# Three rotating PSUM banks in place of two and a separate small one, and an earlier value product

**Profile.** The page is one execution under the profiler, slowest core; times in us unless marked ns, Lnnn a source line. Parts: engine busy times, 40 slices in busy tenths (PEclk is TensorE's granted clock), DMA queues, the critical chain, the costliest instruction groups (busy, mean ns, idle before and its releaser), DMA issues.

```text
span 1324.6 us, 23693 instructions
## 1 busy us (share of the span) xinstructions
PE 1245.1 (94%) x8625; PEld 1156.1 (87%) x8625; DVE 982.6 (74%) x2360; ACT 755.8 (57%) x1415; POOL 564.8 (43%) x548
## 2 busy tenths in 40 slices
PE   5999999999999999999999999995699999999997
PEld 4899899899998989989899898994599999999996
DVE  4677787877878778787787877865577777677774
ACT  5676766767667676676766767653143333334331
POOL 3333344443454434544345443433253364255342
PEclk9999999999999999999999999997799999999999
DMA  7776634536345353443534435340312331232200
GB/s 247 247 241 198 208 132 155 178 119 203 134 158 174 123 200 129 165 169 128 197 124 170 161 132 178 105 143 20 144 66 72 115 107 54 90 114 78 74 29 13
DMA packets 96964, 181.93 MB, mean 137 GB/s; under 512 B 8880, under 2 KB 76822, under 8 KB 96720
## 3 DMA queue, kind: packets, MB, share of 16 engines
q1 hardware_dynamic: 90704, 166.31, 37.2%
q0 software_dynamic: 6144, 14.09, 2.8%
HBM read 149.38 MB, written 33.82 MB: 138 GB/s over the span
## 4 chain that ended last, share of the span: by engine, by line
PE 59%; DVE 26%; ACT 8%; issue 4%; POOL 2%; DMA 1%; SPq 0%; POOLq 0%; DVEq 0%; ACTq 0%
DVE probs L767 6%; PE turn L981 5%; PE hps L1340 4%; PE hps L1341 4%; PE acc L1340 4%; PE hps L1342 4%; PE acc L1341 4%; PE acc L1342 4%; PE scores L927 4%; PE scores L929 4%; PE scores L928 4%; ACT probsT_hi L516 3%; DVE over L857 3%; PE outp L929 3%; PE outp L927 3%
## 5 line engine op out<-in xcount | busy, mean ns | idle before, releaser
L927 PE MATMUL outp<-ctx_hi,probsT_hi 128*128 128x256 f32 (+1 forms) x832 | 245.1, 295 | 0.0
L929 PE MATMUL outp<-ctx_hi,probsT_lo 128*128 128x256 f32 (+1 forms) x832 | 233.6, 281 | 0.0
L928 PE MATMUL outp<-ctx_lo,probsT_hi 128*128 128x256 f32 (+1 forms) x832 | 233.1, 280 | 0.0
L1254 ACT ACTIVATE hid_hi<-hid 128x512 fp32r<-128x512 f32 x128 | 81.0, 633 | 237.9 <-DVE hid L1302 237.9
L927 PE MATMUL scores<-ctxT_hi,qkT_hi 128*128 128x402 f32 x512 | 199.4, 389 | 4.6 <-DVE qkT_lo L655 2.5
L653 DVE TENSOR_TENSOR probsT_lo<-turn,probsT_hi 128x512 fp32r<-128x512 f32 (+1 forms) x256 | 149.9, 586 | 57.7 <-ACT probsT_hi L516 55.5
L928 PE MATMUL scores<-ctxT_lo,qkT_hi 128*128 128x402 f32 x512 | 178.1, 348 | 0.0
L929 PE MATMUL scores<-ctxT_hi,qkT_lo 128*128 128x402 f32 x512 | 178.0, 348 | 0.0
L516 ACT ACTIVATE probsT_hi<-turn 128x512 fp32r<-128x512 f32 (+1 forms) x256 | 131.3, 513 | 75.1 <-PE turn L981 66.1
L456 POOL TENSOR_TENSOR row<-ve,halves 128x1 f32<-128x1 f32 x64 | 35.9, 561 | 292.3 <-DVE ve L753 292.2
L1302 DVE TENSOR_SCALAR hid<-hps,room 128x512 f32<-128x512 f32 x128 | 95.7, 748 | 87.1 <-PE hps L1342 86.8
(11 more groups left out here) (160 smaller groups left out, 3235.3 us busy)
## 6 DMA issues: line engine op xcount, KB each, us to landing
mask_in<-in_mask_BxSxS_ik SPq DMA_DIRECT2D x64, 800.5 KB, 4.5
ctxT_lo_raw<-in_ctx_1024T SPq DMA_DIRECT2D x32, 804.0 KB, 7.4
room<-in_L_ffn_w SPq DMA_DIRECT2D x16, 1024.0 KB, 5.6
ctx_lo_raw<-in_ctx SPq DMA_DIRECT2D x16, 640.0 KB, 7.5
slots<-blank SPq DMA_DIRECT2D x8, 1040.0 KB, 9.4
rows<-slots SPq DMA_DIRECT2D x16, 520.0 KB, 3.4
room<-in_x SPq DMA_DIRECT2D x16, 512.0 KB, 9.2
ctx_lo_raw<-in_ctx SPq DMA_DIRECT2D x16, 512.0 KB
```

The source lines that it names most:

```text
L927: mm(out, w_hi, m_hi, start=first, stop=False)
L928: mm(out, w_hi, m_lo, start=False, stop=False)
L929: return mm(out, w_lo, m_hi, start=False, stop=last)
```

**Timings so far.**

- median of 3 runs: 1329.32 us (1329.22 to 1332.1)
- profiled execution, its own time: 1326.39 us
- its span in the trace: 1324.6 us
- TensorE (PE) matmul busy: 1245.1 us, 94%
- TensorE weight loads (PEld) busy: 1156.1 us, 87%
- VectorE (DVE) busy: 982.6 us, 74%
- ScalarE (ACT) busy: 755.8 us, 57%
- GpSimd (POOL) busy: 564.8 us, 43%
- granted TensorE clock, mean: 0.983

**Task.**

```python
x = x + layernorm(attention(layernorm(x), ctx, mask)) * ln_gamma + ln_beta   # 16 batches of 512 tokens, width 256, context of 1601
#   attention: Q = q @ Wq + bq; K = ctx @ Wk + bk; V = ctx @ Wv + bv
#              softmax(where(mask == 0, -inf, Q @ K.T / 16)) @ V
x = x + moe(layernorm(x))      # top-1 router, 8 experts of width 1024, capacity 1024 rows each
#   gates = softmax(xt @ wg); expert = argmax(gates); pos = place of the token within its expert (cumulative sum)
#   rows past the capacity are dropped; out = (relu(rows @ w1 + b1) @ w2 + b2) * gate
```

**Patch.** There are three `turn` banks and no `small` bank. Value, logits, placing sums and the biases of the setup become groups in the same rotation as the transposes, so that a group waits for the readers of the group three places ahead of it. Groups read by VectorE count on `turn_low`, those that ScalarE copies out on `turn_evac`. In TensorE's step the value product moves from behind the first four context blocks to a place directly behind the last transposes of the probabilities, ahead of the `xn` transposes. The order of instructions on ScalarE and VectorE stays as it was.

```diff
     if tile_ok(t - 1):
         out += [("probs", t - 1, c) for c in range(NC)]
+    if tile_ok(t - 2):
+        out.append(("value", t - 2, 0))
     if batch_ok(b):
         if r == 1:
             out += [("xn", b, 0), ("xn", b, 1)]
         if r == 2:
             out += [("qk", b, 0), ("qk", b, 1)]
+    if batch_ok(b - 2) and r == 3:
+        out.append(("places", b - 2, 0))
     if tile_ok(t - 3):
-        out.append(("xn2", t - 3, 0))
+        out += [("xn2", t - 3, 0), ("logits", t - 3, 0)]
     return out
...
-        turn = [ctx.enter_context(nc.psum_tensor(f"turn{n}", [P, CH], F32)) for n in range(2)]
+        turn = [ctx.enter_context(nc.psum_tensor(f"turn{n}", [P, CH], F32)) for n in range(BANKS)]
         outp = ctx.enter_context(nc.psum_tensor("outp", [P, CH], F32))
-        small = ctx.enter_context(nc.psum_tensor("small", [P, CH], F32))
...
                 n = TURN_NO[group]
-                before = TURNS[n - 2]
+                before = TURNS[n - BANKS]
...
+            def value_product(at):
+
+                t = at.t
+                if t == 2:
+                    pe.wait_ge(S["weights_in"], 32)
+                    pe.wait_ge(S["wv_lo_set"], 1)
+                pe.wait_ge(S["turn_low"], at.count(nth(SPLITS, ("attn", t - 2, 0), t)))
+                bank = turn_bank(at, ("value", t - 2, 0), t, 1)
+                for k in range(KT):
+                    last = three(bank[:, 0:D], attnT_hi[:, k, :], attnT_lo[:, k, :],
+                                 wv_hi[:, k, :], wv_lo[:, k, :], k == 0, k == KT - 1)
+                last.then_inc(S["turn_full"], 1)
...
                     if tile_ok(t - 1):
                         probs_turn(at, c)
+                if tile_ok(t - 2):
+                    value_product(at)
                 if batch_ok(b + 1) and r == 1:
                     xn_turn(at, 0)
                 if tile_ok(t - 1):
...
                     attend(at, 2, 4)
-                if tile_ok(t - 2):
-                    if t == 2:
-                        pe.wait_ge(S["weights_in"], 32)
-                        pe.wait_ge(S["wv_lo_set"], 1)
-                    pe.wait_ge(S["turn_low"], at.count(nth(SPLITS, ("attn", t - 2, 0), t)))
-                    small_free(at, ("value", t - 2), t)
-                    for k in range(KT):
-                        last = three(small[:, D:2 * D], attnT_hi[:, k, :], attnT_lo[:, k, :],
-                                     wv_hi[:, k, :], wv_lo[:, k, :], k == 0, k == KT - 1)
-                    last.then_inc(S["small_full"], 1)
...
-                    small_free(at, ("places", b - 1), t, QT)
+                    bank = turn_bank(at, ("places", b - 1, 0), t, QT)
...
-                    region = small[:, 32:32 + QT * EXPERTS]
+                    region = bank[:, 0:QT * EXPERTS]
...
-                    small_free(at, ("logits", t - 3), t)
+                    bank = turn_bank(at, ("logits", t - 3, 0), t, 1)
```

More of the change, by code:

```diff
@@ L135, in turn_groups @@
             out += [("qk", b, 0), ("qk", b, 1)]
+    if batch_ok(b - 2) and r == 3:
+        out.append(("places", b - 2, 0))
     if tile_ok(t - 3):
-        out.append(("xn2", t - 3, 0))
+        out += [("xn2", t - 3, 0), ("logits", t - 3, 0)]
     return out
-def small_groups(t):
-    out = []
-    if tile_ok(t - 2):
[L145 to L154, removed]
+BANKS = 3
+SETUP_TURNS = [("setup", 0, 0), ("setup", 0, 1), ("product", 0, 0), ("biases", 0, 0)]
+READ_BY_DVE = ("product", "biases", "probs", "attn", "xn", "qk", "value", "places")
+NOT_BY_ACT = ("biases", "value", "places")
 TURNS = SETUP_TURNS + [g for t in range(FIRST_STEP, LAST_STEP + 1) for g in turn_groups(t)]
 TURN_NO = {g: n for n, g in enumerate(TURNS)}
[L157 to L162, removed]
+SPLITS = {g: n for n, g in enumerate(g for g in TURNS if g[0] in READ_BY_DVE)}
+EVACS = {g: n for n, g in enumerate(g for g in TURNS if g[0] not in NOT_BY_ACT)}
 def nth(table, group, t0, per=1):
@@ L286, in attention @@
         scores = ctx.enter_context(nc.psum_tensor("scores", [P, NC, CH], F32))
-        turn = [ctx.enter_context(nc.psum_tensor(f"turn{n}", [P, CH], F32)) for n in range(2)]
+        turn = [ctx.enter_context(nc.psum_tensor(f"turn{n}", [P, CH], F32)) for n in range(BANKS)]
         outp = ctx.enter_context(nc.psum_tensor("outp", [P, CH], F32))
-        small = ctx.enter_context(nc.psum_tensor("small", [P, CH], F32))
         S = {}
         for name in ("consts wqk_in weights_in wv_hi_set wv_lo_set bcast_in blank_set blanks_out "
-                     "turn_full turn_evac turn_low small_full small_read logits_read setup_done "
+                     "turn_full turn_evac turn_low setup_done "
                      "x_in0 x_in1 ctxT_in0 ctxT_in1 ctx_in0 ctx_in1 ctx_in2 mask_in xres_in0 xres_in1 xres_in2 xres_in3 "
@@ L366, in step @@
                     if t == -1:
-                        sp.wait_ge(S["small_full"], 1)
+                        sp.wait_ge(S["turn_full"], TURN_NO[("biases", 0, 0)] + 1)
                     if tile_ok(t):
@@ L476, in step @@
                     if t == FIRST_STEP + 2:
-                        pool.wait_ge(S["small_read"], 1)
+                        pool.wait_ge(S["turn_low"], SPLITS[("biases", 0, 0)] + 1)
                     xk = xb[(b + 1) % 2]
@@ L536, in qk_high @@
                 g = ("qk", at.batch + 1, m)
-                evac(at, g, at.t, QT, qkT_hi[(at.batch + 1) % 2][:, m, :], turn[TURN_NO[g] % 2][:],
+                evac(at, g, at.t, QT, qkT_hi[(at.batch + 1) % 2][:, m, :], turn[TURN_NO[g] % BANKS][:],
                      func=ACT.Identity, bias=qbias[:, m:m + 1])
@@ L562, in probs_high @@
                 g = ("probs", t - 1, c)
-                bank = turn[TURN_NO[g] % 2]
+                bank = turn[TURN_NO[g] % BANKS]
                 if c < NC - 1:
@@ L573, in step @@
                     g = ("attn", t - 2, 0)
-                    evac(at, g, t, 1, attnT_hi[:].rearrange("p k q -> p (k q)"), turn[TURN_NO[g] % 2][:, 0:KT * P])
+                    evac(at, g, t, 1, attnT_hi[:].rearrange("p k q -> p (k q)"), turn[TURN_NO[g] % BANKS][:, 0:KT * P])
                 for c in range(NC):
@@ L589, in step @@
                         g = ("xn", b + 1, k)
-                        evac(at, g, t, QT, xnT_hi[:, k, :], turn[TURN_NO[g] % 2][:])
+                        evac(at, g, t, QT, xnT_hi[:, k, :], turn[TURN_NO[g] % BANKS][:])
                 if batch_ok(b + 1) and r == 2:
@@ L610, in step @@
                     g = ("xn2", t - 3, 0)
-                    evac(at, g, t, 1, xn2T[:].rearrange("p k q -> p (k q)"), turn[TURN_NO[g] % 2][:, 0:KT * P])
+                    evac(at, g, t, 1, xn2T[:].rearrange("p k q -> p (k q)"), turn[TURN_NO[g] % BANKS][:, 0:KT * P])
                 if batch_ok(b + 1) and r == 0 and t > FIRST_STEP:
@@ L626, in step @@
                 if tile_ok(t - 3):
-                    act.wait_ge(S["small_full"], at.count(nth(SMALL_NO, ("logits", t - 3), t)))
+                    g = ("logits", t - 3, 0)
                     if (t - 3) % QT == 0 and t - 3 > 0:
                         act.wait_ge(S["below_set"], at.count(lambda t: (t - 3) // QT))
-                    a.activation(logits[:, (t - 3) % QT, :], small[:, 0:EXPERTS], ACT.Copy) \
-                        .then_inc(S["logits_read"], 1)
+                    evac(at, g, t, 1, logits[:, (t - 3) % QT, :], turn[TURN_NO[g] % BANKS][:, 0:EXPERTS])
             for n, dst in enumerate((wq_t, wk_t, mqk_hi)):
@@ L636, in _ @@
                 act.wait_ge(S["turn_full"], n + 1)
-                a.activation(dst[:].rearrange("p k n -> p (k n)"), turn[n % 2][:], ACT.Copy).then_inc(S["turn_evac"], 1)
+                a.activation(dst[:].rearrange("p k n -> p (k n)"), turn[n % BANKS][:], ACT.Copy).then_inc(S["turn_evac"], 1)
             act.wait_ge(S["weights_in"], 32)
@@ L649, in low @@
             def low(at, group, t0, per, out, psum, hi, bias=None):
-                dve.wait_ge(S["turn_evac"], at.count(nth(TURN_NO, group, t0, per)))
+                dve.wait_ge(S["turn_evac"], at.count(nth(EVACS, group, t0, per)))
                 if bias is None:
@@ L669, in qk_low @@
                 par, g = (at.batch + 1) % 2, ("qk", at.batch + 1, m)
-                low(at, g, at.t, QT, qkT_lo[par][:, m, :], turn[TURN_NO[g] % 2][:], qkT_hi[par][:, m, :],
+                low(at, g, at.t, QT, qkT_lo[par][:, m, :], turn[TURN_NO[g] % BANKS][:], qkT_hi[par][:, m, :],
                     bias=qbias[:, m:m + 1])
@@ L712, in step @@
                     flat = lambda a: a.rearrange("p k q -> p (k q)")
-                    low(at, g, t, 1, flat(attnT_lo[:]), turn[TURN_NO[g] % 2][:, 0:KT * P], flat(attnT_hi[:]))
+                    low(at, g, t, 1, flat(attnT_lo[:]), turn[TURN_NO[g] % BANKS][:, 0:KT * P], flat(attnT_hi[:]))
                 if tile_ok(t - 1):
@@ L781, in step @@
                 if tile_ok(t - 2):
-                    dve.wait_ge(S["small_full"], at.count(nth(SMALL_NO, ("value", t - 2), t)))
```

(57 more changed lines are left out.)

**Effect.** New time over old: 0.9843, so faster.

The changed kernel takes 1307.84 us (median of 4 runs, 1305.56 to 1309.03) against 1329.27 us for the kernel before (4 runs, 1325.99 to 1332.1). The ratio is 0.9843 with a 95% interval of 0.9822 to 0.9864, a gain of some 21 us. The profiled execution took 1309.03 us, with a span of 1307.2 us at a granted clock of 0.982.

A forecast was written before the change was run, and what follows sets the result against it. The prediction took TensorE to bound the attention stage and summed 0.24, 0.15 and 0.65 to 1.04 us a batch, times 16 batches about 17 us. It forecast 1313 us, 1304 to 1325.

The forecast's parts named there:

- What bounds the stage: Attention stage, 200 to 800 us: TensorE bounds it, idle only 20.6 us over about eleven batches, all five kinds of wait.
- The wait of the probabilities' second transpose for the bank of the attention result: Quarter 0: 2.6 us in eleven times, 0.24 us a batch; with three banks it asks for the logits' bank, long read.
- The wait of the xn transposes for the bank of the next batch's first projection: Quarter 2: 1.7 us in eleven, 0.15 us a batch; with the change only the logits ask for it, nine matmuls later.
- the largest term: Quarter 1: the value product, ahead of both token transposes, ends VectorE's wait for it, so xn is ready 0.65 us sooner.
- the stop ahead of the token transposes: Quarter 1: wait for the third probability chunk's bank, 0.30 us; not added, since TensorE would only reach the xn wait sooner.
- The sum: Per batch: 0.24 and 0.15 for two bank waits and 0.65 for xn, together 1.04 us.
- The way to slower: After quarter 3: a stalled VectorE read of the placing sums holds the attention transpose about 1 us a batch; near 1337 us.
- The exponential of quarter 1: Quarter 1: starts some 0.3 us later, behind two later evictions, which the later xn transposes cover.
- The wait for ScalarE's copy of the attention result: TensorE's wait for ScalarE's attn, 5.9 us from 200 to 800 us, stays, because ScalarE's own queue sets it.

**Why the prediction came near in time with one of its terms wrong.**

The main cause of the 21 us is that three stops of TensorE are gone from every batch, each a wait for a PSUM bank whose low part VectorE had not yet written: the second transpose of the probabilities in quarter 0, the transposes of the next batch's tokens in quarter 1, and in quarter 2 the transposes of `xn2`, the tile normalized again ("xn" in the trace and below). With three waits put back into the changed kernel at these places it took 1326.94 us beside 1330.18 for the kernel before (ratio 0.9973), against 1307.84 us without them.

- **What bounds the stage** was right: TensorE, and its waits were what could be won, though they were worth more than their idle time. No other engine had to get faster: VectorE was busy for 982.6 us before and 982.5 after. TensorE's share of the chain of work that ended last went from 59% to 74%.
- **The wait of the probabilities' second transpose for the bank of the attention result (quarter 0), put at 0.24 us a batch**, was rightly named and mis-sized: it was worth 0.44, and putting it back alone cost 0.46 (1316.36 us). **The wait of the xn transposes for the bank of the next batch's first projection (quarter 2), put at 0.15**, was worth 0.34; put back alone it cost 0.28 (1312.73 us). Both sizes were the idle time of the wait's row. That counts from the end of the matmul before, but a score matmul's row lasts 0.34 us while the next starts 0.19 us after it when nothing holds it, so idle time misses what the overlap was worth. The Trainium skill (Perfetto Trace Analysis, section Tensor Engine Instruction) says that the end of a TensorE row is computed from the instruction's size and not observed; the trace fits that, in that a row reporting 0.23 us of idle time went with 0.44 us lost.
- **The step that failed is the largest term: 0.65 us a batch because VectorE, no longer waiting for the value product, would have xn ready sooner in quarter 1.** Two rows had been joined that lie in different steps: VectorE waited for the value product in quarter 1, but TensorE's idle time before xn lay in quarter 0. That wait is still there, 0.71 us each time before and 0.73 after. In quarter 1 the way by xn exists, but it was worth 0.13 us: there the xn transposes started 0.06 us after VectorE's xn ended before the change, and some 0.25 us after it with the change, and TensorE took 0.39 and 0.26 us from the matmul ahead of them to the one behind (means of ten batches).
- **What quarter 1 gained (0.63 us) was mostly the stop ahead of the token transposes, of which the prediction said that it adds nothing.** With three banks and the value product left in its old place, quarter 1 fell from 14.32 to 13.84 us (0.48), while the hidden wait for xn stayed. A stop at the same point, put back into the changed kernel without holding up VectorE, cost quarter 1 0.43 us (1315.26 us). Moving the value product, with the banks already there, gave the other 0.15, of which xn is 0.13. This last part is read from the traces; no run put the xn wait back by itself.
- **The sum**, 1.04 us a batch, stands against 1.42 measured. The term with the wrong cause (0.65) came out at the size of what really happened in quarter 1 (0.63), by luck; the 0.38 us missing are the two mis-sized waits (0.20 and 0.19). The forecast of 1313 us was some 5 us too slow for that reason.
- **The two halves of the change overlap.** The banks alone save 1.27 us a batch (1310.44 us), the move alone 0.62 (1321.29 us), both together 1.42 and not 1.89, since either one removes the same stop in quarter 1: with a third bank the token transposes find one free already, and with two the moved value product fills the time until theirs is.
- **The way to slower did not come about.** It was that VectorE's read of the router's placing sums stalls and holds up the transpose of the attention result. The read took 184 ns (median of 16) before and after, and no attention transpose waited for it. The exponential of quarter 1, expected 0.3 us later, was not later either: it started 9.99 us after the quarter's first score matmul in both kernels. The wait for ScalarE's copy of the attention result stayed, as forecast: 5.9 us before, 6.4 after, under another instruction's name.

The Trainium skill (Perfetto Trace Analysis, section Optimization Strategy) says that one gap repeating on the engine that should be saturated can mean too little SBUF or PSUM for the next tile. This trace agrees: three such gaps, once in each batch, went away with one more bank in the rotation.

**What to carry to other kernels.**

Price a stop of TensorE from start to start, against the same pair of instructions where nothing holds them; idle time in the waits list gave between none and two thirds of what the stops here cost. Where a transpose starts at a fixed short time after its input in every batch (here 0.06 us), it was most likely waiting, even with no idle time in its row. Before two rows of a waits list are joined into one cause, find both in the timeline: equal counts and sizes don't put them into the same step. Where a bank is released by the second of two readers, independent work of the right length between its last writer and its next user can do the same as one more bank, as it did in quarter 1 (13.70 us a quarter with the move alone, 13.84 with the bank alone, 14.32 with neither), and the two gains don't add.

**What the runs showed of the hardware.**

A VectorE instruction on 128x4 elements took 2.91 us in 14 of 16 batches. The summary of its line in the kernel before (min, median and max in ns), then a GpSimd instruction that ran at the same time in one of these batches:

```profile
L857 DVE TENSOR_SCALAR over<-place x16: 160/2908/2918, 127.4 to 920.4; 128x4 f32<-128x4 f32 x16
```

```profile
404.66 2.96 POOL L444 TENSOR_TENSOR ctx_lo<-ctx_lo_raw,ctx_hi 128x1280 fp32r<-128x1280 f32 x1
```

In that batch the VectorE row starts at 404.74 and ends at 407.65, and the GpSimd row ends at 407.62. In all 14 batches this GpSimd instruction ran and the VectorE row ended some 0.03 us after it. In the last two it didn't run, and the same VectorE instruction took 0.16 us:

```profile
896.93 0.16 DVE L857 TENSOR_SCALAR over<-place 128x4 f32<-128x4 f32 x1
```

So the 2.91 us are, as far as these rows can show, a wait for GpSimd, and the change left that as it was. The Trainium skill (SBUF — State Buffer, section SBUF: two separate sides) says that a shared port pair goes to one of the two engines by an exclusive lock for a whole instruction: to a GpSimd instruction, or to one of VectorE in a two-port mode or with two SBUF inputs. These rows fit that, though none shows in which mode the VectorE instruction ran. The VectorE instruction just ahead of it, of the same operation and shape, started at 404.67, within 0.01 us of the GpSimd row, and took 0.16 us.
